# Attention over user histories: weighted sums from two rows of x per product, first loads in another order, gate one step later

## What was changed

Weighted sums take two rows of x in one product: 32 weights (16 of each row) and 256 columns. Of the result's four blocks two are wanted, (even weights, even row) and (odd weights, odd row); ScalarE copies all 256 columns and two 0/1 matrices, `fold` and `fold_odd`, pick and add the wanted ones. The 25th row stays a product of its own. The masked sums keep one row per product. Apart from that, the first tile of x is loaded in two halves, the order of the first loads is another, the small gathers are issued one a slot, and the hiding of scores, the turned Wv, the gate, and the short-term sums come at later places.

```diff
+LONE_ROW_AFTER = ROWS // 2 - CG
+HALF = 12
+HIDE_AT = 5
-POOL_CONSTANTS = 15
+POOL_CONSTANTS = 20
-GATE_STEP = 3
+GATE_STEP = 4
-        wx = sb("wx", [P, 2, PAIR, D])
+        wx = sb("wx", [P, 2, PAIR, 2 * D])
...
+        def x_parts(n):
+            return ((0, HALF), (HALF, ROWS)) if n == 0 else ((0, ROWS),)
...
-                sp.dma_start(x[:, i, :], items_t[n, :, :]).then_inc(x_loaded[i], 16)
+                for (a, b), loaded in zip(x_parts(n), (x_loaded, x_rest)):
+                    sp.dma_start(x[:, i, a * D:b * D], items_t[n, :, a * D:b * D]).then_inc(loaded[i], 16)
...
             load(1)
+            load(2)
             for j in range(BLOCKS):
                 sp.dma_start(decay_s[j * Q32:(j + 1) * Q32, :], age_t[j, :, :]).then_inc(ld_age_s, 16)
-            load(2)
+            load(3)
+            load(4)
             sp.dma_start(wv[:, :], Wv).then_inc(ld_wv, 16)
-            load(3)
+            load(5)
             sp.dma_start(gw[:, :], gate_w.broadcast_to([P, 2])).then_inc(ld_small, 16)
-            for dst, src in ((gb, gate_b), (gam, gamma), (bet, beta)):
-                sp.dma_start(dst[:, :], src.unsqueeze(0).broadcast_to([P, src.shape[0]])).then_inc(ld_small, 16)
-            for n in range(4, NTILE):
+            sp.dma_start(gb[:, :], gate_b.unsqueeze(0).broadcast_to([P, 1])).then_inc(ld_small, 16)
+            load(6)
+            for dst, src in ((gam, gamma), (bet, beta)):
+                sp.dma_start(dst[:, :], src.unsqueeze(0).broadcast_to([P, D])).then_inc(ld_norm, 16)
+            for n in range(7, NTILE):
                 load(n)
...
+            link(nc.gpsimd.memset(fold_odd[:, :], 0.0))
+            for c in range(CG):
+                select(fold_odd[:, :], ALU.not_equal, [[-1, TU]], -32 * c - TU, 1, 1.0)
...
-                if i == 4 and g < NGROUP:
+                if i == 6 and g < NGROUP:
                     gather(g)
-                if n in (1, 3, 5):
-                    gather_context((n + 1) // 2)
+                if 1 <= n < 2 * NGROUP - 1:
+                    gather_context(n + 1)      # one of the eight a slot, not two
...
+            def sum_row_pairs(dst, blk, s, t, col):
+                for j in range(ROWS // 2):
+                    c, m = 32 * ((j + col) % CG), 2 * j
+                    nc.tensor.matmul(dst[c:c + 2 * TU, 0:2 * D], blk[:, s % 2, t, m:m + 2, :].rearrange("p r u -> p (r u)"),
+                                     x[:, at(s, t), m * D:(m + 2) * D],
+                                     start=(j < CG), stop=(j >= ROWS // 2 - CG and j != LONE_ROW_AFTER))
+                c, m = 32 * ((LONE_ROW_AFTER + col) % CG), ROWS - 1
+                return nc.tensor.matmul(dst[c:c + TU, 0:D], blk[:, s % 2, t, m, :], x[:, at(s, t), m * D:(m + 1) * D],
+                                        start=False, stop=True)
...
-                    ins = nc.tensor.matmul(ps_group[:, c + t * TU:c + (t + 1) * TU], wx[:, s % 2, t, :], fold[:, :],
-                                           start=True, stop=True)
+                    users = ps_group[:, c + t * TU:c + (t + 1) * TU]
+                    nc.tensor.matmul(users, wx[:, s % 2, t, 0:D], fold[:, :], start=True, stop=False)
+                    ins = nc.tensor.matmul(users, wx[:, s % 2, t, D:2 * D], fold_odd[:, :], start=False, stop=True)
...
-                sum_rows(wx_bank(s, t), pblk, s, t, 1).then_inc(wx_done, 1)
+                sum_row_pairs(wx_bank(s, t), pblk, s, t, 1).then_inc(wx_done, 1)
...
-                nc.scalar.activation(wx[:, s % 2, t, :], wx_bank(s, t)[:, 0:D], ACT.Copy).then_inc(wx_copied, 1)
+                nc.scalar.activation(wx[:, s % 2, t, :], wx_bank(s, t)[:, 0:2 * D], ACT.Copy).then_inc(wx_copied, 1)
...
-                if n == 0:
+                if n == 2:
                     log_decay()
...
-                    if 2 < i < 3 + LAST and k == 0 and fin and has(s, 0):
+                    if 2 < i < 3 + LAST and k == 2 and fin and has(s, 0):
                         short_term(g - 1, i - 3)
...
-                if s == 1:
-                    setup_hide()
-                if s == 2:
+                if s == 3:
                     setup_wv()
                 if s == GATE_STEP:
                     setup_gate()
+                if s == GATE_STEP + 1:
+                    setup_last_weights()
...
                 for i in range(DOTS):
+                    if s == 1 and i == HIDE_AT:
+                        setup_hide()
+                        group_hide(0)
```

More of the change, by code:

```diff
@@ L96, in build @@
         own = sb("own", [P, TU])
-        fold = sb("fold", [P, TU])
+        fold, fold_odd = sb("fold", [P, TU]), sb("fold_odd", [P, TU])
         own_rows = sb("own_rows", [P, CG * 2, TU])
@@ L160, in build @@
         x_loaded = [sem(f"x_loaded{i}") for i in range(SLOTS)]
+        x_rest = [sem(f"x_rest{i}") for i in range(SLOTS)]
         ld_weights, ld_wv, ld_alpha = sem("ld_weights"), sem("ld_wv"), sem("ld_alpha")
-        ld_mask_s, ld_age_s, ld_mask_u, ld_small = sem("ld_mask_s"), sem("ld_age_s"), sem("ld_mask_u"), sem("ld_small")
+        ld_mask_s, ld_age_s, ld_mask_u, ld_small, ld_norm = (
+            sem("ld_mask_s"), sem("ld_age_s"), sem("ld_mask_u"), sem("ld_small"), sem("ld_norm"))
         last_gathered = sem("last_gathered")
@@ L169, in build @@
         decay_ln, tiny_ready = sem("decay_ln"), sem("tiny_ready")
-        gate_in, gate_exp, rows_ready = sem("gate_in"), sem("gate_exp"), sem("rows_ready")
+        gate_in, gate_exp, gate_ready, rows_ready = sem("gate_in"), sem("gate_exp"), sem("gate_ready"), sem("rows_ready")
         short_part = sem("short_part")
@@ L215, in at, with x_wait @@
             return (s * PAIR + t) % SLOTS
+        def x_parts(n):
+            return ((0, HALF), (HALF, ROWS)) if n == 0 else ((0, ROWS),)
+        def x_wait(n, part):
+            tiles = [m for m in range(n % SLOTS, n + 1, SLOTS) if len(x_parts(m)) > part]
+            return (x_loaded if part == 0 else x_rest)[n % SLOTS], 16 * len(tiles)
         def has(s, back, n=NPAIR):
@@ L367, in slot, with gather_context @@
                     products(n - 1)
-                if i == 4 and g < NGROUP:
+                if i == 6 and g < NGROUP:
                     gather(g)
-                if n in (1, 3, 5):
-                    gather_context((n + 1) // 2)
[L373 to L378, removed]
+                if 1 <= n < 2 * NGROUP - 1:
+                    gather_context(n + 1)
+            def gather_context(j):
+                q, (dst, src) = j // 2, ((pop_taken, pop_rows), (age_taken, age_rows))[j % 2]
+                nc.gpsimd.indirect_dma_start(
+                    out=dst[:, q, :], out_offset=None, in_=src,
+                    in_offset=bass.IndirectOffsetOnAxis(ap=first_row[:, q:q + 1], axis=0)).then_inc(last_gathered, 16)
             pool.wait_ge(rows_ready, 1)
             gather_context(0)
+            gather_context(1)
             slots(slot)
@@ L387, in _, with sum_rows @@
         def _(pe):
-            def sum_rows(dst, blk, s, t, col):
+            def sum_rows(dst, blk, s, t, col, loaded=()):
                 for m in range(ROWS):
+                    for a, part_loaded, count in loaded:
+                        if a == m:
+                            pe.wait_ge(part_loaded, count)
                     c = 32 * ((m + col) % CG)
@@ L427, in masked_sums @@
                 s, t = divmod(n, PAIR)
-                pe.wait_ge(x_loaded[n % SLOTS], 16 * (n // SLOTS + 1))
+                loaded = [(a, *x_wait(n, j)) for j, (a, b) in enumerate(x_parts(n))]
                 pe.wait_ge(mblk_ready, n + 1)
@@ L431, in masked_sums @@
                     pe.wait_ge(wx_copied, n - WX_BEHIND - 1)
-                sum_rows(sum_bank(s, t), mblk, s, t, 0).then_inc(sum_done, 1)
+                sum_rows(sum_bank(s, t), mblk, s, t, 0, loaded).then_inc(sum_done, 1)
             def weighted_sums(n):
@@ L441, in weighted_sums @@
                     pe.wait_ge(mean_copied, n + WX_BEHIND)
-                sum_rows(wx_bank(s, t), pblk, s, t, 1).then_inc(wx_done, 1)
+                sum_row_pairs(wx_bank(s, t), pblk, s, t, 1).then_inc(wx_done, 1)
             def sum_weights(g):
                 pe.wait_ge(wsum_ready, g)
+                if g == 1:
+                    pe.wait_ge(gate_ready, 1)
                 nc.tensor.matmul(ps_fin[:, 0:1], wsum_blk[:, :, :].rearrange("p t u -> p (t u)"), ones[:, :],
@@ L478, in slot @@
                     make_long(g)
-                if n == 2 * PAIR - 1:
+                if n == 5:
                     pe.wait_ge(ld_wv, 16)
@@ L595, in slot @@
                         copy_query(n - 1)
-                    if n == PAIR * GATE_STEP + 1:
+                    if n == PAIR * GATE_STEP + 2:
                         exp_gate()
@@ L704, in setup_gate @@
             def setup_gate():
-                dve.wait_ge(ld_small, 64)
+                dve.wait_ge(ld_small, 32)
+                dve.wait_ge(ld_norm, 32)
                 dve.wait_ge(last_gathered, 2 * NGROUP * 16)
```

(11 more changed lines are left out.)

## The program it belongs to

```python
alpha = softplus(decay_alpha) + 1e-06
decay = exp(-alpha * age) * maskf
mean_hist = (items * maskf[..., None]).sum(1) / (maskf.sum(1) + 1e-06)
q = mean_hist @ Wq.T;  k = items @ Wk.T;  v = items @ Wv.T
scores = where(mask, q . k * scale + log(decay + 1e-12), -inf)
long_term = softmax(scores) . v
# lk: 5 items that end at the user's count of valid ones
short_term = (items * lk[..., None]).sum(1) / denom
g = sigmoid([mean_pop, mean_rec] @ gate_w.T + gate_b)     # means over the same 5 items
user = g * short_term + (1.0 - g) * long_term
out = layernorm(user) * gamma + beta
```

## The kernel as it stood

| | before |
|---|---|
| median of 3 runs | 196.21 us (193.79 to 199.17) |
| profiled execution, own time / span | 194.6 us / 192.9 us |
| DVE (VectorE) busy | 159.2 us (83%) |
| PE (TensorE) busy | 144.4 us (75%) |
| POOL (GpSimd) busy | 142.8 us (74%) |
| ACT (ScalarE) busy | 111.5 us (58%) |
| DMA | 55.57 MB, mean 288 GB/s |

### Profiler output for the unedited kernel

How to read it: one execution, slowest core, us unless ns; L and a number is a source line. 1 busy time by engine, 2 the same in 40 slices (tenths; PEclk the granted TensorE clock), 3 DMA queues, 4 the chain that set the end, 5 groups by cost and what they waited for, 6 DMA issues and landing times. The chain is left out here.

```text
span 192.9 us, 9424 instructions
## 1 busy us (share of the span) xinstructions
PE 144.4 (75%) x3413; PEld 123.2 (64%) x3413; DVE 159.2 (83%) x1349; ACT 111.5 (58%) x646; POOL 142.8 (74%) x167
## 2 busy tenths in 40 slices
PE   0185388789398968789899678996776899876891
PEld 0173255559278948678889567786665698674770
DVE  5339499969049999999899999887999499799933
ACT  2012736474339747858687758485669276767510
POOL 6405986879948976989899885999878298778411
PEclk9998557669879999999999999999999699999998
DMA  5899989999958998999899998899889782000000
GB/s 130 295 364 319 396 334 413 423 414 416 407 187 313 356 398 305 394 352 383 329 325 410 426 367 331 306 385 422 305 329 291 253 328 63 18 0 3 19 3 14
DMA packets 7870, 55.57 MB, mean 288 GB/s; under 512 B 2064, under 2 KB 3344, under 8 KB 3728
## 3 DMA queue, kind: packets, MB, share of 16 engines
q1 hardware_dynamic: 7008, 53.59, 73.0%
q0 software_dynamic: 576, 1.33, 2.5%
q10 hardware_dynamic: 240, 0.05, 0.1%
HBM read 54.70 MB, written 0.26 MB: 285 GB/s over the span
## 5 line engine op out<-in xcount | busy, mean ns | idle before, releaser
L811 DVE SCALAR_TENSOR_TENSOR junk_v<-x,ps_query 128x128 f32<-128x128 f32 x576 | 128.4, 279 | 9.8 <-ACT query L537 9.5
L314 POOL TENSOR_TENSOR gprod<-x,query 128x512 f32<-128x512 f32 x64 | 71.7, 1140 | 22.1 <-ACT query L537 22.1
L502 ACT ACTIVATE gprod<-gprod 128x128 f32<-128x128 f32 x224 | 66.4, 299 | 21.8 <-POOL gprod L314 21.7
L392 PE MATMUL ps_acc<-x,mblk 128*16 128x128 f32 x1600 | 62.7, 296 | 13.1 <-issue 9.7
L392 PE MATMUL ps_acc<-x,pblk 128*16 128x128 f32 x1600 | 57.7, 280 | 14.6 <-ACT mean_p L528 6.8
L392 PEld LDWEIGHTS ps_acc<-x,mblk 128*16 128x16 f32 x1600 | 48.8, 104 | 19.1 <-issue 11.7
L392 PEld LDWEIGHTS ps_acc<-x,pblk 128*16 128x16 f32 x1600 | 48.2, 99 | 19.3 <-issue 12.9
L811 DVE DVE_READ_ACCUMULATOR junk_v<-x,ps_query 128x1 f32 x576 | 47.2, 82 | 0.0
L502 ACT ACTIVATION_READ_ACCUMULATOR gprod<-gprod 128x1 f32 x224 | 42.4, 189 | 0.0
L302 POOL TENSOR_TENSOR pblk<-own,ex 128x400 f32<-128x400 f32 x32 | 27.7, 866 | 3.4 <-ACT ex L548 2.3
L292 POOL TENSOR_TENSOR mblk<-own,mask_f 128x400 f32<-128x400 f32 x32 | 27.7, 866 | 0.5 <-DVE mask_f L639 0.5
(11 more groups left out here) (102 smaller groups left out, 91.6 us busy)
## 6 DMA issues: line engine op xcount, KB each, us to landing
x<-in_r_hist_items_dram SPq DMA_DIRECT2D x32, 1600.0 KB, 8.9
decay_s<-in_r_hist_age_hours_dram SPq DMA_DIRECT2D x4, 100.0 KB, 10.6
out_dram<-y SPq DMA_DIRECT2D x4, 64.0 KB, 4.4
mask_u<-in_r_hist_mask_dram SPq DMA_DIRECT2D x1, 100.0 KB, 8.0
wq<-in_L_rec_Wq_dram SPq DMA_DIRECT2D x1, 64.0 KB, 7.4
wk<-in_L_rec_Wk_dram SPq DMA_DIRECT2D x1, 64.0 KB, 7.8
wv<-in_L_rec_Wv_dram SPq DMA_DIRECT2D x1, 64.0 KB, 16.4
gam<-in_L_rec_ln_gamma_dram SPq DMA_DIRECT2D x1, 64.0 KB
```

The lines of the kernel that those rows point to most:

```text
L314: nc.gpsimd.tensor_tensor(gprod[:, t, a * D:b * D].rearrange("p (r d) -> p r d", d=D), rows(at(s, t), r0 + a, r0 + b), query[:, s % 2, t, ...
L392: ins = nc.tensor.matmul(dst[c:c + TU, 0:D], blk[:, s % 2, t, m, :], x[:, at(s, t), m * D:(m + 1) * D], start=(m < CG), stop=(m >= ROWS - CG))
L502: ins = nc.scalar.activation(src, src, ACT.Copy, accum_out=score[:, s % 2, t, DOTS + r:DOTS + r + 1])
L811: ins = V.scalar_tensor_tensor(out=junk_v[:, t, r, :], in0=x[:, at(s, t), r * D:(r + 1) * D], scalar=1.0, in1=c_query[t], op0=ALU.mult, op ...
```

## Measured

Change in run time: -4.9%.

| | before | after |
|---|---|---|
| median of 10 runs each | 196.4 us (193.3 to 199.2) | 185.6 us (183.7 to 187.5) |
| ratio, 95% interval | | 0.951 (0.944 to 0.958) |
| profiled execution, own time / span | 194.6 / 192.9 us | 184.1 / 182.3 us |
| DVE busy | 159.2 us | 158.7 us |
| PE matmul and weight-load instructions, each | 3413 | 2709 |

A forecast was written before the change was run, and what follows sets the result against it. The prediction took VectorE to bound the kernel from 60 us on, with most of its idle time before that and in the tail. 196.2 - 6.5 - 1.5 + 0.7 + 0.4 = 189.3, stated as 189.0 us, range 184.5 to 193.5.

The forecast's parts named there:

- The step that failed: Two-row weighted sums on TensorE: seven rounds of 128 columns either way, so more weight loads (99 ns each) but no time.
- The gate: VectorE's 7.0 us wait for the last small gather: earlier issue and use one step later hide it nearly whole, minus 6.5 us.
- The head: First loads: x1 and x2 go ahead of the ages, so TensorE's later two waits for x shrink, minus 1.5 us.
- the decay's exp and ln: On ScalarE, now behind tile 2's query: may cost VectorE up to 2 us, partly hidden in existing waits, plus 0.7 us.
- The tail: End of the kernel: the wider copy and doubled folds reach VectorE's path only here, plus 0.4 us.

## Review

### Why the time was in range and half of the reason was missed

The forecast was 189.0 us (184.5 to 193.5) from 196.2; measured were 185.6 from 196.4, a ratio of 0.951 (0.944 to 0.958).

**Main cause.** Two causes share the gain, and the forecast had only one. The one it missed: TensorE had been short of instructions. Before, it stood still for 16.6 us with "issue" as the releaser, 12.8 us of it after 70 us, mostly in the middle of a sum and for nothing that a semaphore shows; after, for 0.2 us in all. VectorE's waits between 60 us and the tail, most of them for queries that came behind such pauses, fell from 6.6 us to 0. With the two-row sums alone the kernel took 190.5 us (ratio 0.981, 0.973 to 0.988), the pauses were 0.4 us and these waits 1.3 us. With the full change but each two-row product made of two again (same weights, columns, copy and folds) it took 193.2 us (0.994, 0.985 to 1.003), and the pauses were 10.6 us. So it is the number of instructions, not the shape. And with all loads of x from the eleventh on cut to a 25th of their bytes, the old 25 products a sum ran without a pause after 70 us. The instructions come in packets of 16 KB, one for 256 of them, and in the kernel before every pause behind the first tile's sum falls where such a block ends. While the loads fill the DMA engines, the packet for the next block starts a median of 3.0 us after TensorE entered the block before it, and 0.4 us after with the loads cut. At 5.5 us a block that is often too late, and at the 6.7 us that a block lasts after the change it is in time.

The other cause is the schedule, that is the later gate and the order of the first loads: VectorE's waits ahead of 60 us fell from 18.9 to 13.7 us (17.5 with the two-row sums alone), where the forecast had expected its gain.

**The step that failed** said of the two-row products that "TensorE gains weight loads (99 ns each) rather than time", and put their effect on VectorE at nothing but for the tail. The column count was right: seven rounds of 128 either way. But it took the engine's time from busy rows, and left out 6.6 us of VectorE's waits. The page before had the sign of it, in the row of the masked sums, with a DMA share of 0.92 and more beside it:

```profile
L392 PE MATMUL ps_acc<-x,mblk 128*16 128x128 f32 x1600 | 62.7, 296 | 13.1 <-issue 9.7
```

After, this idle time is 3.4 us, put down to x. The rows of the weight loads do not tell. Those of the weighted sums have 12.9 us by issue before and 13.0 after, with the pauses gone. With the loads cut and no pause after 70 us they have this:

```profile
L393 PEld LDWEIGHTS ps_acc<-x,pblk 128*16 128x16 f32 x1600 | 48.5, 99 | 18.4 <-issue 12.5
```

The Trainium skill ("Runtime: NRT & Kernel Launch", "Instruction fetch mechanics") calls the cost of passing a 16 KiB boundary "mostly hidden". With a DMA share of 0.10 the measurement agrees; with 0.94 it differs, as single pauses at a boundary reached 2.44 us.

**The gate.** The forecast took 6.5 us for hiding VectorE's wait of 7.0 us for the last small gather. That wait did go, and the gather was in time, but by itself the step was mispriced. With the later gate alone the kernel took 193.4 us, ratio 0.996 (0.989 to 1.003): 8.2 us of waits for queries stood between 48 and 71 us. In this case, the engines that make the queries were hardly ahead of VectorE when its own wait went. TensorE's pauses had a part in that (1.60 us ahead of the first of these waits), but not all of it: with the two-row sums and the later gate, and 0.2 us of pauses, waits of 4.27 and 1.86 us still stood there. That kernel gave a ratio of 0.971 (0.960 to 0.983). The intervals of 0.981 and 0.971 overlap, so whether and how much the later gate pays beside the two-row sums is not settled by the times; in the traces VectorE's idle time to 60 us fell from 17.5 to 16.0 us by it, and what it waited for between there and the tail from 1.3 to 0.

**The head.** The forecast took 1.5 us off, since tiles of x would come earlier, and added 0.7 for the decay's exp and ln. The order of loads did more than that: against the two-row sums with the later gate, the full change has 2.4 us less of idle VectorE ahead of 60 us (16.0 and 13.7), and its profiled span is 2.2 us shorter (184.5 and 182.3). But the gain stands elsewhere. TensorE's waits for the second and later tiles of x ahead of 45 us fell from 3.4 us before to 1.9, as forecast, yet VectorE's waits ahead of 45 us are the same with the old order of loads and the new, 9.9 and 10.0 us: its wait for alpha went from 3.3 to 1.5, the one for TensorE's product of the query and key weights grew from 1.8 to 2.8, and the decay's, new, was 1.1 (forecast as up to 2 us; 1.6 in two other runs of this order), and one for a query shrank by 0.3. All of the 2.4 us lies in the two waits for queries at 48 to 58 us. The ratios, 0.971 and 0.951, stand against medians of 192.7 and 196.4 us for the kernel before, the times are 186.5 and 185.6, and I did not run the load order by itself, so its share of the time is open.

**The tail.** The forecast added 0.4 us for the wider copy and the second fold. It was 1.9 in the profiled execution. Two waits grew: for TensorE's product with the sums of weights from 0.7 to 2.3 us, and for the last fold from 2.1 to 2.4. With the two-row sums alone, and with the later gate beside them, the first was 1.6 and 1.5 us and the tail 1.2 and 1.1 us longer than before; this is the part that goes with the copy and the folds (a pair's folds took 1.1 us instead of 0.6). The rest comes with a lower granted clock. TensorE, after, in the stretches ahead of and in the sum that ran at half clock:

```profile
162.00:165.80 3.80, 1.65 (x27) 0.82 (x26) 3.80 (x35) 2.75 (x19) 3.32 (x5) 1.00 0.00 0
165.80:169.00 3.20, 3.19 (x27) 1.35 (x27) 3.20 (x32) 1.57 (x10) 1.31 (x2) 0.50 0.08 23
```

After an idle time of 2.16 us the granted clock was 0.50 (1.2 GHz) and this sum's 256-column products took 2.79 us, while those of the next took 1.50 at 1.00 (2.4 GHz). With the two-row sums alone the sum behind the same idle time of 2.16 us ran in 1.50. Before, the sum that followed an idle time of 2.37 us took 1.70 us; in the old form with the loads cut it took 3.07, at a clock of 0.52. So the drop is not tied to the two-row products. These are single executions.

**The whole.** By stage the forecast had -7.3 us in the head, 0 in the middle and +0.4 in the tail; the traces have -5.3, -6.6 and +1.9. That the time fell into the range is in part luck: a missed gain of 6.6 us was offset by a head and a tail priced too well, together by 3.5 us, and the range was 9 us wide. How the parts add up is not settled. The two-row sums alone gave 0.981, everything but them took 189.0 to 194.8 us in four runs (for 193.0 to 198.9 before), and the whole gave 0.951.

### What to carry over

Suspect late instructions where matmuls wait for "issue" inside a run of equal ones and the DMA share beside them is near one; the matmuls' rows show it, those of the weight loads do not. Then count instructions, not only columns: here one product of 256 columns in place of two of 128 was worth having though the columns streamed are the same. Before pricing a removed wait of the limiting engine at its full length, look where the engines that feed it stand at that moment. And where two changes remove waits of one engine, try them together as well as apart.

### What the runs showed of the hardware

- TensorE, with about 213 matmul and weight-load instructions a tile (6826 in 32 tiles), lost up to 2.44 us at once between two products of one sum. With each two-row product made of two it lost up to 2.89 us; the DMA share in 147 to 152 us, around that pause, was 0.97. At a DMA share of 0.10 the kernel before had no such pause after 70 us.
- Its instruction queue moved one packet of 16 KB for about 256 instructions (27 and 21 packets for 6826 and 5418 matmuls and weight loads). The pauses of all runs, but for those at the first tile's sum, stood at the same place of a block of 256, and TensorE went on 1.3 to 1.6 us after the packet had landed (the kernel before).
- A packet of instructions took a median of 0.95 us with the DMA engines full and 1.12 us with them nearly idle, but started 3.0 and 0.4 us after TensorE had entered the block before it.
- Two-row products, 32 weights by 256 columns, took 390 ns a record on average where 16 weights by 128 columns took 280; at full clock a whole weighted sum took 1.67 us in 26 records (24 of two rows) and 1.70 us in 50.
